# Routed FFN, linear attention, routed FFN: the second sequence's second half normalised behind the first rank product, single-tile waits on TensorE, last combine on GpSimd

### Which function is being tuned?

```python
x = x + 0.5 * ffn(layernorm(x))      # x: (2, 1024, 128) f32
x = x + attn(layernorm(x))           # 16 heads of 8, rope, relu(q), relu(k),
x = x + 0.5 * ffn(layernorm(x))      # causal cumulative sums of k v^T and of k, then wo

def ffn(x):
    scores = softmax(xf @ gate_w.T)                  # 8 experts
    _, sel = top_k(scores + expert_bias, 2)
    top = take_along_axis(scores, sel)               # two scores per token
    # rows sorted by expert; each row scaled by its score, then
    h = silu(row @ w1[e]) * (row @ w3[e])            # 128 -> 352
    out[token] += h @ w2[e]                          # 352 -> 128
```

### What was edited?

The step ("normalise", 1, 1) moves from before CHOOSE_B to just after PLACE_A of the first routing. There the rank product, and on ScalarE the scaling of all rows of the first sequence, stand ahead of it. Before each transpose TensorE now waits for that one normalised tile instead of once for all four. The last of the four groups of the very last combine goes from the vector engine (an add, and a fused multiply and add) to GpSimd (add, multiply, add), with semaphores of its own.

```diff
@@ plan()
     route(0, CHOOSE_A)
-    order += [("normalise", 1, 0), ("normalise", 1, 1)]
+    order += [("normalise", 1, 0)]
     for step in range(CHOOSE_B, PLACE_E + 1):
         route(0, step)
         if step == PLACE_A:
-            order += [("logits", 1, 0), ("logits", 1, 1)]
+            order += [("normalise", 1, 1), ("logits", 1, 0), ("logits", 1, 1)]
     route(1, CHOOSE_A)
@@ store_out(b), SyncE
-                    sp.wait_ge(S["x_ok"], b * GROUPS + i + 1)
+                    if (b, i) == (1, GROUPS - 1):
+                        sp.wait_ge(S["last_x_ok"], 1)
+                    else:
+                        sp.wait_ge(S["x_ok"], b * GROUPS + i + 1)
@@ GpSimd
+            def combine_last():
+
+                t = slice(TB - TG, TB)
+                g.wait_ge(y_back[1][GROUPS - 1], 16 * 2)
+                g.tensor_tensor(back[:, 1, t, 0], back[:, 1, t, 0], back[:, 1, t, 1], ALU.add).then_inc(S["last_sum_ok"], 1)
+                g.wait_ge(S["last_sum_ok"], 1)
+                g.tensor_scalar(back[:, 1, t, 0], back[:, 1, t, 0], 0.5, None, ALU.mult).then_inc(S["last_sum_ok"], 1)
+                g.wait_ge(S["last_sum_ok"], 2)
+                g.tensor_tensor(x_sb[:, 1, t], back[:, 1, t, 0], x_sb[:, 1, t], ALU.add).then_inc(S["last_x_ok"], 1)
...
+                elif what == "combine" and args == [BATCH + 1, GROUPS - 1]:
+                    combine_last()
@@ transpose_norm(b, norm, h), TensorE
-                pe.wait_ge(xn_ok[b], norm * TB + (h + 1) * HALF)
                 if norm == FFN_2:
                     pe.wait_ge(S["v_ok"], (b + 1) * TB)
                 for t in range(HALF):
+                    pe.wait_ge(xn_ok[b], norm * TB + h * HALF + t + 1)
                     ins = pe.transpose(NORM_T[h][:, t * P:(t + 1) * P], xn[:, b, h * HALF + t, :], ident)
@@ VectorE
                 elif what == "combine":
-                    combine(*args)
+                    if args != [BATCH + 1, GROUPS - 1]:
+                        combine(*args)
```

More of the change, by code:

```diff
@@ L328, in macaron @@
             y_ok ysb_ok qkv_ok roped_ok v_ok qk_ok q_tr qt_ok kv_ok sums_mm
-            times_ok parts_mm den_ok past_ok state_ok attn_ok attn_tr attnt_ok proj_ok x_ok own_v own_x summed_ok out_st v_ones minus_ok""".split()
+            times_ok parts_mm den_ok past_ok state_ok attn_ok attn_tr attnt_ok proj_ok x_ok own_v own_x summed_ok out_st v_ones minus_ok last_sum_ok last_x_ok""".split()
         S = {n: sem(n) for n in names}
```

### Where does the old version spend its time?

How to read it: one execution, slowest core, us unless ns; L and a number is a source line. 1 busy time by engine, 2 the same in 40 slices (tenths; PEclk the granted TensorE clock), 3 DMA queues, 4 the chain that set the end, 5 groups by cost and what they waited for, 6 DMA issues and landing times.

```text
span 390.3 us, 8183 instructions
## 1 busy us (share of the span) xinstructions
PE 309.6 (79%) x2281; PEld 278.1 (71%) x2281; DVE 221.3 (57%) x808; ACT 147.8 (38%) x435; POOL 241.7 (62%) x237
## 2 busy tenths in 40 slices
PE   2553999998967899997852888999887799998960
PEld 2443999998766788876741776888676699798850
DVE  6680684222183888886595559898838722431213
ACT  2452484544414323223560332323246554343420
POOL 3207577777786787782436377777755377777750
PEclk9999999999969999999995899999999999999995
DMA  8626678776572322233037432322233676976615
GB/s 212 130 107 186 192 241 257 224 223 196 160 238 86 103 65 89 66 95 96 18 126 244 146 97 60 93 66 89 86 118 108 211 231 206 303 203 202 204 51 168
DMA packets 44201, 58.52 MB, mean 150 GB/s; under 512 B 6776, under 2 KB 38016, under 8 KB 44160
## 3 DMA queue, kind: packets, MB, share of 16 engines
q1 hardware_dynamic: 37120, 41.75, 36.7%
q0 software_dynamic: 5888, 12.07, 9.8%
q10 hardware_dynamic: 1152, 4.19, 2.9%
HBM read 46.58 MB, written 11.40 MB: 149 GB/s over the span
## 4 chain that ended last, share of the span: by engine, by line
PE 35%; POOL 23%; DVE 13%; DMA 12%; issue 8%; ACT 7%; SPq 0%; ACTq 0%; POOLq 0%; DVEq 0%
PE bank L577 14%; POOL kv L471 8%; POOL xs L440 8%; PE bank L605 8%; DMA xs<-rows_scr,row_from 6%; POOL y_scr L448 6%; PE bank L637 5%; PE bank L522 2%; PE bank L589 2%; ACT rows L754 2%; DMA y_scr<-y_sb,row_i 2%; DVE at_lane L1003 2%; DMA back<-y_scr 2%; DVE xn L900 2%; DVE hid L1029 1%
## 5 line engine op out<-in xcount | busy, mean ns | idle before, releaser
L577 PE MATMUL bank<-xs_t,w_up 128*128 128x128 f32 x1104 | 148.7, 285 | 9.8 <-DVE hid L1029 6.0
L577 PEld LDWEIGHTS bank<-xs_t,w_up 128*128 128x128 f32 x1104 | 138.0, 199 | 18.0 <-DVE hid L1029 7.3
L448 POOL DMA_INDIRECT y_scr<-y_sb,row_i x92 | 91.5, 995 | 50.8 <-ACT y_sb L780 33.0
L440 POOL DMA_INDIRECT xs<-rows_scr,row_from x92 | 90.2, 980 | 50.8 <-issue 22.3
L1029 DVE TENSOR_TENSOR hid<-silu,bank 128x384 f32<-128x384 f32 x92 | 50.6, 550 | 93.9 <-PE bank L577 91.8
L605 PE MATMUL bank<-w_sb,hid 128*128 x552 | 79.2, 280 | 3.9 <-DVE own L1104 1.8
L605 PEld LDWEIGHTS bank<-w_sb,hid 128*128 128x128 f32 x552 | 69.4, 193 | 6.4 <-issue 5.1
L768 ACT ACTIVATE silu<-bank 128x384 f32<-128x384 f32 x92 | 45.2, 491 | 58.9 <-PE bank L577 56.3
L776 ACT ACTIVATE xs_t<-bank 128x128 f32<-128x128 f32 x92 | 25.4, 276 | 50.7 <-PE bank L589 50.7
L637 PE MATMUL bank<-kv,consts_sb 128*128 128x288 f32 x128 | 38.0, 419 | 6.3 <-POOL kv L471 5.7
L589 PE MATMUL bank<-consts_sb,xs 128*128 128x128 f32 x92 | 27.0, 294 | 18.9 <-DMA xs<-rows_scr,row_from 18.7
(11 more groups left out here) (103 smaller groups left out, 297.6 us busy)
## 6 DMA issues: line engine op xcount, KB each, us to landing
w_up<-in_L_ffn_w_dram SPq DMA_DIRECT2D x184, 176.0 KB
rows_scr<-rows ACTq DMA_DIRECT2D x8, 512.0 KB, 4.1
back<-y_scr SPq DMA_DIRECT2D x16, 256.0 KB, 4.3
xs<-rows_scr,row_from POOLq DMA_INDIRECT x92, 3.5
y_scr<-y_sb,row_i POOLq DMA_INDIRECT x92
x_sb<-in_L_attn_x_dram SPq DMA_DIRECT2D x4, 256.0 KB, 4.3
w_sb<-in_L_ffn_w_dram SPq DMA_DIRECT2D x2, 512.0 KB, 7.2
out_dram<-x_sb SPq DMA_DIRECT2D x8, 128.0 KB, 2.4
```

The costliest lines, as they stand in the source:

```text
L440: g.indirect_dma_start(xs[:, n % RING, :], None, rows_scr[b], bass.IndirectOffsetOnAxis(ap=row_from[:, b, j:j + 1], axis=0)).then_inc(xs_i ...
L448: g.indirect_dma_start(y_scr[b], bass.IndirectOffsetOnAxis(ap=row_i[:, b, j:j + 1], axis=0), y_sb[:, b, j, :], None).then_inc(y_out[b], 16)
L577: ins = pe.matmul(up_bank[:, c * P:(c + 1) * P], w_up[:, n % W_RING, w, c * P:(c + 1) * P], xs_t[:, n % XT_RING, :], start=True, stop=True)
```

### How fast was the old version?

| what | value |
|---|---|
| median of 3 runs | 394.5 us (391.35 to 395.32) |
| profiled execution, its own time | 392.09 us |
| its span | 390.3 us |
| TensorE / weight load busy | 309.6 us (79%) / 278.1 us (71%) |
| VectorE / GpSimd / ScalarE busy | 221.3 us (57%) / 241.7 us (62%) / 147.8 us (38%) |
| the chain that ended last | PE 35%, POOL 23%, DVE 13%, DMA 12%, issue 8%, ACT 7% |
| GpSimd add of 128x256 f32 (`roped`, L461) | 729 ns, mean of 16 |
| ScalarE copy of a transposed half, 128x512 (L738), near 20 us | 0.60 us |
| first gather (L440) starts | 29.70 us |

### What did the forecast say?

The prediction took one chain to bound the kernel at the start: the first sequence's routing, then its gathers. Its terms +1.3 - 1.2 + 0 gave +0.1 us, so no change: 394.4 us, range 391.2 to 397.0.

### Faster or slower?

The kernel now needs 1.6% more time.

The changed kernel takes 400.86 us (median of 6 runs, 398.02 to 403.38) where the kernel before took 394.51 us (median of 6 runs in the same measurement, 391.35 to 397.16). The ratio is 1.0157, with a 95% interval of 1.0094 to 1.022: it is slower, by some 6 us. Ratios and intervals here leave out runs over 1.5% above the fastest of their kernel, so a ratio can differ a little from the quotient of two medians. The profiled execution took 403.38 us and has a span of 401.5 us, 11.2 us above the span of before. It is the slowest of the six, so its pieces add up to more than the medians do.

A forecast was written before the change was run, and what follows sets the result against it.

The forecast's parts named there:

- late start: At the start, row-number products queue behind sixteen router products; the first gather moves from 29.7 to about 31, plus 1.3 us.
- overlap of transposes with the normalising: Single-tile waits let transposes run under the normalising: minus 1.1 us together in later stages, and 0.1 at the start.
- Zero: At the end, GpSimd's three operations of about 0.73 us run from about 385.8 to 388.0, costing nothing.
- strongest way to slower: Overlaps fall where TensorE was not waited for, row numbers slip 2.5 us, GpSimd takes 1.5 us longer: 398.5 us.

### Why was the prediction wrong?

Forecast were 394.4 us, within 391.2 to 397.0, and a change within 1%; 400.86 us were measured, ratio 1.0157. The prediction had three terms: a late start (+1.3 us), overlap of transposes with the normalising (-1.2), and nothing for the last combine on GpSimd.

**The main cause is GpSimd's closing drain.** GpSimd's queue closes with a DRAIN, and this ends 7.6 us after GpSimd's last instruction in every trace. Before the change that last instruction was the final scatter. The drain ended at 388.1 us, and the last store landed at 389.9, so it cost nothing, with 1.8 us to spare. The change puts three instructions on GpSimd at the very end, up to 393.7 us. The drain ends at 401.3, 5.7 us after the last store landed (395.6), and the program cannot close before it. With this part of the change alone the kernel took 1.88% longer (1.08% to 2.68%); with the two others alone it took 0.9995 of the time before. A memset of 128x1 that nobody waits for, put on GpSimd behind the vector engine's last combine in the kernel before, cost 1.69% (0.82% to 2.56%), though no data path had changed. So the arithmetic is the smaller part.

**The step that failed is "Zero" for the end.** The prediction put the move of the last combine to GpSimd at nothing: it followed the arithmetic up to its last instruction and expected it to end at 388.0 us, as the vector engine's did. That had two faults. It took the end of the data path for the end of the program; the drain that followed was worth about 5.5 us (the wait of SyncE's queue at the close grew from 0.2 to 5.8). And the arithmetic itself ended 10.3 us after the start of the last scatter, where the vector engine's had ended after 8.45 us: 1.9 us later. Most of this is the data: GpSimd could start only 7.6 us after the start of the last scatter, which is 387.2 in the time of the trace before, where the prediction had 385.8. The three operations then took 2.7 us with their gaps, where it had 2.2. The prediction's strongest way to slower did price slower arithmetic, at 1.5 us, but no drain. The two faults make the 7.4 us by which the stretch behind the last scatter grew in the profiled execution.

**The start: right mechanism, the size too small.** The prediction said that putting the normalising behind the rank product frees the rank product, but that TensorE's queue then holds the row-number products back, and that the first gather comes 1.3 us later. In the changed kernel it came 1.9 us later, counted from the transpose of the gate matrix, which takes out that the constants landed 0.78 us later in that run. Three things were off. The prediction let eight of the sixteen router products run ahead of ScalarE's copy of the last transposes. In the queue all sixteen stand behind the last transposes, and they took 3.42 us, so that the row-number products began at 29.75 us, which is 28.97 in the time of the trace before; the prediction had 28.2. Against that, the sixteen row-number products took 0.77 us in one go, not the 1.3 us taken from groups that were being waited for. And from the end of these products to the gather the trace before has 1.82 us (27.88 to 29.70), so that the predicted end of 29.5 gives 31.3 and not 31. With the order alone changed, the gather came 2.7 us later, as the transposes then wait for all four tiles, and the kernel took 1.005 of the time before (1.0004 to 1.0097). With the same step placed one place further back, behind the row-number products, the gather came 2.2 us earlier than before, so it was this order in TensorE's queue, and not ScalarE's, that held it back.

**The single-tile waits: right in sign, with the place wrong.** Forecast were 1.2 us less, nearly all of it in the later stages. Alone they made the kernel 0.994 of the time before (0.9899 to 0.9981), about 2.4 us, with the forecast 1.2 inside the interval. But 1.6 us came ahead of the first gather, where the prediction had put 0.1. Two halves that ScalarE normalises stand in the chain at the start, each followed by 1.09 us of transposes. With these beside the normalising, the first half let ScalarE go on 0.9 us earlier and the second released the rank product another 0.7 us earlier. The prediction had counted the normalising of the vector engine in the later stages. The moved step and the single-tile waits together leave no change (0.9995, 0.9951 to 1.0038), which is what the prediction had for these two; as its terms missed at the start, that the sum fits is in part luck.

**What stays open.** How much of the start's shift reaches the end can't be read from one pair of traces. In the kernel with only the added memset, which is the kernel before up to its last microseconds, the same vector product (`hid`) starts between 1.1 us earlier and 4.1 us later than in the profile before, depending on where one looks. So differences of a few microseconds in the middle were taken from the timed ratios alone, and the 3.8 us by which the last scatter itself is later in the profile after may be no more than this spread. Why GpSimd's drain takes 7.6 us, and whether it would be as long in a kernel without indirect DMA, was not tried.

### What carries over to other kernels?

Look at how each engine's queue closes before giving an engine work at the end: here GpSimd's last instruction has to end 7.6 us ahead of the last store's landing, and even a memset of 0.10 us that came later than that made the program wait 5.9 us. When a step is moved back in a list that all engines walk, follow it through every queue and ask what now stands behind it; the wait that it frees (2.21 us here) can be smaller than the one it makes (4.58 us). Waiting for single tiles instead of four gave 0.6% here with no step moved; look for it where one engine writes several tiles, another takes them up one by one, and the chain is waited for.

### What did the runs show of the hardware?

- GpSimd's closing DRAIN took 8.78, 8.37 and 7.70 us, behind a scatter, an arithmetic instruction and a memset. The figures differ by where its shown start lies: before the end of the last instruction, and with the scatter even 0.2 us before that instruction's start. The ends lie 7.6 us behind the end of that instruction in all. ScalarE's took 0.31 us, the vector engine's 0.46 and that of TensorE's weight queue 0.71.
- GpSimd's add of 128x256 took 0.94 us at first and its second add 0.72, when the vector engine was done (its last operation ended at 391.36, during the first add). The Trainium skill, "Perfetto Trace Analysis", section "Per-engine timelines", advises timing GpSimd by the spacing of the starts rather than by the span shown; by that the first two operations took 1.04 and 0.94 us here, and the sum is the same as the one used above.
- TensorE's granted clock at the turn to the second stage varies from run to run. From 116 to 124 us it was 1.00 of full speed (2.4 GHz) in the profile before and 0.50 (1.2 GHz) in that after; the twelve products of one tile took 1.34 us in the one and 2.57 in the other:

```profile
118.99 1.34 PE bank L577 x12
```

```profile
121.94 2.57 PE bank L592 x12
```

The first line is of the chain of waits before, the second of that after. Both have a dip, at another time: before, the clock was 0.59 and 0.55 in the two stretches of 4 us from 108 us on, and 1.00 from 116; after, it was 1.00 up to 112, 0.57 in the next 4 us and 0.50 to 124. TensorE had been busy for 2.47 of the 4 us ahead of the dip before, and for 2.01 of them after.
